# Two expert stages around an attention: scatters, checks and attention batches placed earlier

### Which function is being tuned?

```python
x = x + 0.5 * ffn(layernorm(x))
x = x + attention(layernorm(x))      # per batch: relu(q), relu(k), v; v k^T, times q; divided; projected
x = x + 0.5 * ffn(layernorm(x))

def ffn(x):
    scores = x @ gate_w.T                           # 8 experts
    mult1, mult2, idx = sparse_mixer_top2(scores)   # two experts for each row and their weights
    for e in range(8):
        w_tok = mult1 * (idx[:, 0] == e) + mult2 * (idx[:, 1] == e)
        h = silu(x @ w1[e].T) * (x @ w3[e].T)       # 512 wide
        out = out + w_tok[:, None] * (h @ w2[e].T)
    return out

def sparse_mixer_top2(scores):
    # m1, m2: the best two scores; for each of them
    factor = max(abs(scores), m)
    mask = (m - scores) / factor > 0.02             # masked out of the softmax
    ...
```

### What was edited?

In the prologue the batches of stage 0 are routed in groups of 1, 1, 1, 2, 3 and not 1, 2, 2, 3, and the scatters of batch 0 stand right behind the routing of batch 0, with the rstd of loads 5, 6 and 7 before and between them. Both stages look for full tiles after two batches already (M0 = 2), and one tile is then released. Its rows are loaded ahead of the weights of tiles 1 to 3. The table steps after batches 4 and 5 and the routing of the last group move from the prologue, or from early half steps, to half steps 6 to 19; scatters of the last group move from half steps 9 to 14, and pads from 14 to 19. Stage 1 begins one step earlier (STEP0[1] 43, not 44), and attention batches 4 to 7 stand 7 half steps apart. ScalarE's copy of the absolute scores is gone: the factor is max(-S, top), worked out on VectorE tile by tile.

```diff
--- before.py
+++ after.py
@@ -28,7 +28,7 @@
 BL = NB // NL
 
 
-GROUPS = ((1, 2, 2, 3), (1,) * NB)
+GROUPS = ((1, 1, 1, 2, 3), (1,) * NB)
 TG = 3 * TPB
 
 
@@ -62,9 +62,9 @@
 
 
 
-CHECKS = tuple(tuple((m, full_after(m)) for m in ms) for ms in ((3, 4, 5), (3, 4, 5, 6, 7)))
+CHECKS = tuple(tuple((m, full_after(m)) for m in ms) for ms in ((2, 3, 4, 5), (2, 3, 4, 5, 6, 7)))
 EARLY = tuple(c[-1][1] for c in CHECKS)
-M0 = 3
+M0 = 2
 
 
 def before_check(f, m):
@@ -85,8 +85,8 @@
 
 
 
-STEP0 = (4, 44)
-START = (54, 57, 60, 63, 74, 82, 90, 98)
+STEP0 = (4, 43)
+START = (54, 57, 60, 63, 70, 77, 84, 91)
 WOVEN = GROUPS[0][-1]
 END = 2 * (STEP0[1] + NS + 2)
 AHEAD = 4
@@ -166,7 +166,6 @@
         shift2 = sb("shift2", [P, NT])
         xnT = sb("xnT", [C, 2, TB])
         S = sb("S", [P, NT, E])
-        Sabs = sb("Sabs", [P, NT, E])
         top = sb("top", [P, TG, 8])
         top_at = sb("top_at", [P, TG, 8], U32)
         gap = sb("gap", [P, TG, K, E])
@@ -451,9 +450,11 @@
 
             def step(f, c, half):
                 if half == 0 and c == -AHEAD:
-                    for i in range(AHEAD):
+                    load_weights(f, 0)
+                    load_rows(f, 0)
+                    for i in range(1, AHEAD):
                         load_weights(f, i)
-                if half == 0 and 0 <= c + AHEAD < AHEAD:
+                if half == 0 and 0 < c + AHEAD < AHEAD:
                     load_rows(f, c + AHEAD)
                 if half == 0 and AHEAD <= c + AHEAD < ALWAYS:
                     load_tile(f, c + AHEAD)
@@ -546,7 +547,7 @@
                        allow_small_or_imprecise_dtypes=True)
             g.iota(spare_row[:], [[P, NS]], base=SPARE_AT - (NS - SPARE) * P, channel_multiplier=0,
                    allow_small_or_imprecise_dtypes=True).then_inc(consts_ready, 1)
-            for n in range(3, NL):
+            for n in range(3, 5):
                 load_rstd(n)
             g.memset(head_mask[:], 1.0)
             g.memset(vv[:, :, :, C:VW], 1.0).then_inc(pool_own, 1)
@@ -566,9 +567,12 @@
             pool.wait_ge(pads_cleared, 1)
             g.iota(pad_rows[:, :, C:C + 1].bitcast(I32), [[P, E + SPARE], [0, 1]], base=K * T,
                    channel_multiplier=1).then_inc(consts_ready, 1)
+            load_rstd(5)
             for b in range(NB - WOVEN):
                 for j in range(TPB):
                     scatter(0, b, j)
+                if b < 2:
+                    load_rstd(6 + b)
 
             def step(f, c, half):
                 if half == 1 and 0 <= c - 1 < ALWAYS:
@@ -585,7 +589,7 @@
                         scatter(1, t // TPB, t % TPB)
                 return stage
 
-            rest = [(lambda b=b, j=j: scatter(0, b, j), 9 + TPB * (b - NB + WOVEN) + j)
+            rest = [(lambda b=b, j=j: scatter(0, b, j), 14 + TPB * (b - NB + WOVEN) + j)
                     for b in range(NB - WOVEN, NB) for j in range(TPB)]
             weave(step, rest,
                   (scatter_group(3), 20), (scatter_group(2), 19), (scatter_group(1), 18), (scatter_group(0), 17),
@@ -603,13 +607,14 @@
                                                 scale=r[:, t:t + 1])
                 last.then_inc(ready, 1)
 
-            def xn(b, f=1):
+            def xn(b, f=1, tiles=range(TPB)):
 
                 act.wait_ge(shift_ready, NL + b + 1 if f else b // BL + 1)
-                for t in range(TPB * b, TPB * (b + 1)):
+                for t in (TPB * b + j for j in tiles):
                     last = nc.scalar.activation(xrow[:, :, t, 0:C], X[:, t:t + 1, :].broadcast_to([P, K, C]),
                                                 ACT.Identity, bias=shift[:, t:t + 1], scale=rstd[:, t:t + 1])
-                last.then_inc(xn_ready, 1)
+                if tiles.stop == TPB:
+                    last.then_inc(xn_ready, 1)
 
             def xnT_copy(b, f=1):
                 act.wait_ge(xnT_ps_ready, NB * f + b + 1)
@@ -622,8 +627,7 @@
                 if f:
                     act.wait_ge(gap_ready, len(GROUPS[0]))
                 ps = scores_ps if f else scores0_ps[b % 2]
-                copy(S[:, TPB * b:TPB * (b + 1), :], ps)
-                copy(Sabs[:, TPB * b:TPB * (b + 1), :], ps, ACT.Abs).then_inc(S_ready, 1)
+                copy(S[:, TPB * b:TPB * (b + 1), :], ps).then_inc(S_ready, 1)
 
             def routing_tanh(b, f=1):
 
@@ -634,23 +638,24 @@
 
 
             xn(0, 0)
-            xn(1, 0)
+            xn(1, 0, range(0, 1))
             xnT_copy(0, 0)
-            xn(2, 0)
+            xn(1, 0, range(1, TPB))
             scores_copy(0, 0)
             xnT_copy(1, 0)
+            xn(2, 0)
+            scores_copy(1, 0)
+            xnT_copy(2, 0)
+            routing_tanh(0, 0)
             for b in range(3, NB):
                 xn(b, 0)
-                scores_copy(b - 2, 0)
-                xnT_copy(b - 1, 0)
-                if b == 3:
-                    routing_tanh(0, 0)
-                if b == 6:
-                    routing_tanh(2, 0)
-            scores_copy(NB - 2, 0)
-            xnT_copy(NB - 1, 0)
+                if b > 5:
+                    routing_tanh((2, 4)[b - 6], 0)
+                scores_copy(b - 1, 0)
+                xnT_copy(b, 0)
+                if b == 4:
+                    routing_tanh(1, 0)
             scores_copy(NB - 1, 0)
-            routing_tanh(4, 0)
 
             def x_copy(f, c):
                 act.wait_ge(xT_ps_ready[f], c + 1)
@@ -722,9 +727,9 @@
                 first = nc.scalar.value_load(pad_tab[0:1, f, e:e + 1], min_val=0, max_val=XROWS - P)
                 nc.scalar.dma_start(sorted_rows[f][bass.ds(first, P), :], pad_rows[:, e, :]).then_inc(pads_written, 16)
 
-            rest = [(lambda: routing_tanh(NB - 1, 0), 6)]
+            rest = [(lambda: routing_tanh(NB - 1, 0), 11)]
             for e in range(E):
-                rest += [(lambda e=e: write_pad(0, e), 14 + e), (lambda e=e: write_pad(1, e), START[NB - 1] + 17 + e)]
+                rest += [(lambda e=e: write_pad(0, e), 19 + e), (lambda e=e: write_pad(1, e), START[NB - 1] + 17 + e)]
             weave(step, rest,
                   (routing_tanh, 14), (scores_copy, 12), (xnT_copy, 11), (xn, 10), (attT_copy, 7), (kv_copy, 4),
                   (q_copy, 4), (xn2T_copy, 3), (xn2_rows, 2))
@@ -765,7 +770,10 @@
                 dve.wait_ge(dve_own, own.next())
                 best = top[:, 0:n, 0:K].unsqueeze(3).broadcast_to([P, n, K, E])
                 v.tensor_tensor(gap[:, 0:n], S[:, rows].unsqueeze(2).broadcast_to([P, n, K, E]), best, ALU.subtract)
-                v.tensor_tensor(factor[:, 0:n], Sabs[:, rows].unsqueeze(2).broadcast_to([P, n, K, E]), best, ALU.max)
+
+                for t in range(n):
+                    v.scalar_tensor_tensor(factor[:, t], S[:, rows.start + t:rows.start + t + 1, :].broadcast_to([P, K, E]),
+                                           -1.0, top[:, t, 0:K].unsqueeze(2).broadcast_to([P, K, E]), ALU.mult, ALU.max)
                 for t in range(n):
                     last = v.max_index(top_at[:, t, :], top[:, t, :], S[:, rows.start + t, :])
                 last.then_inc(dve_own, 1)
@@ -1063,35 +1071,55 @@
             for n in range(1, 5):
                 load_stats(n)
                 load_shift(n - 1)
+            load_stats(5)
             route_top(0, 0)
+            load_shift(4)
             route_choose(0, 0)
-            load_shift(4)
             route_count(0, 0)
             place_rows(0, 0)
             place_sums(0, 0)
             slot_rows(0, 0)
-            for n in range(5, NL):
-                load_stats(n)
-                if n > 5:
-                    load_shift(n - 1)
-            load_shift(NL - 1)
-            for b in (2, 4):
-                route_top(b, 0)
-                route_choose(b, 0)
-                route_count(b, 0)
-                place_rows(b, 0)
-                known(b, 0)
-                place_sums(b, 0)
-                slot_rows(b, 0)
-                for m in ((3,), (4, 5))[b // 2 - 1]:
-                    early_places(0, m)
-                    early_tables(0, m)
+            load_shift(5)
+            route_top(1, 0)
+            route_choose(1, 0)
+            load_stats(6)
+            route_count(1, 0)
+            place_rows(1, 0)
+            known(1, 0)
+            place_sums(1, 0)
+            slot_rows(1, 0)
+            route_top(2, 0)
+            early_places(0, 2)
+            route_choose(2, 0)
+            early_tables(0, 2)
+            load_shift(6)
+            route_count(2, 0)
+            load_stats(7)
+            place_rows(2, 0)
+            known(2, 0)
+            place_sums(2, 0)
+            slot_rows(2, 0)
+            route_top(4, 0)
+            early_places(0, 3)
+            route_choose(4, 0)
+            early_tables(0, 3)
+            load_shift(7)
+            route_count(4, 0)
+            place_rows(4, 0)
+            known(4, 0)
+            place_sums(4, 0)
+            slot_rows(4, 0)
+
+            def early(m):
```

(46 more changed lines are left out.)

### What did one profiled run look like?

One profiled execution on the slowest core, in us unless ns is written; L12 is line 12 of the kernel. 1 busy time (PEld: TensorE's weight loads), 2 busy tenths in 40 slices (PEclk: granted clock), 3 DMA queues, 4 the chain that ended last, 5 costly groups with the idle time before them and its releaser, 6 DMA issues.

```text
span 333.3 us, 7699 instructions
## 1 busy us (share of the span) xinstructions
PE 274.5 (82%) x2260; PEld 261.0 (78%) x2260; DVE 155.6 (47%) x710; ACT 136.8 (41%) x372; POOL 160.5 (48%) x200
## 2 busy tenths in 40 slices
PE   1662399999999999998675697997999999999930
PEld 0552398999999999997573587896999999999930
DVE  7678454222222547666754266174556322222352
ACT  4550233444444455653440444335453344444410
POOL 5277767753333443526876207347275433333330
PEclk9999999999999999999978599599999999999995
DMA  5998389876666784334128045343457856777743
GB/s 153 387 394 313 93 215 342 279 259 236 237 234 238 245 272 159 142 129 145 48 103 292 19 145 177 126 151 136 145 193 252 268 190 232 265 253 250 232 135 110
DMA packets 43448, 68.27 MB, mean 205 GB/s; under 512 B 5616, under 2 KB 29552, under 8 KB 43280
## 3 DMA queue, kind: packets, MB, share of 16 engines
q1 hardware_dynamic: 36688, 57.58, 50.4%
q0 software_dynamic: 4416, 9.12, 8.3%
q10 hardware_dynamic: 2304, 1.07, 1.1%
HBM read 16.79 MB, written 12.15 MB: 87 GB/s over the span
## 4 chain that ended last, share of the span: by engine, by line
PE 64%; issue 10%; DVE 8%; POOL 7%; ACT 5%; DMA 4%; SPq 1%; ACTq 1%; DVEq 0%; POOLq 0%
PE bank L1254 36%; PE bank L1264 14%; POOL sorted_rows L506 4%; PE bank L1305 2%; PE bank L1236 2%; DMA Y<-results 2%; ACT xrow L610 2%; PE bank L1139 1%; POOL rstd L499 1%; POOL results L513 1%; ACT xn L602 1%; PE bank L1320 1%; DVE stats L742 1%; DVE hT L951 1%; PE bank L1345 1%
## 5 line engine op out<-in xcount | busy, mean ns | idle before, releaser
L1254 PE MATMUL bank<-xT,w 128*128 128x128 f32 x1184 | 152.6, 284 | 1.1 <-ACT xT L597 0.6
L1254 PEld LDWEIGHTS bank<-xT,w 128*128 128x128 f32 x1184 | 144.7, 199 | 3.0 <-ACT xT L597 1.6
L513 POOL DMA_INDIRECT results<-y,xg x74 | 72.1, 974 | 111.1 <-ACT y L666 104.5
L951 DVE TENSOR_TENSOR hT<-bank,silu 128x512 f32<-128x512 f32 x74 | 50.9, 688 | 108.1 <-PE bank L1254 103.5
L1264 PE MATMUL bank<-w_sb,hT 128*128 x592 | 78.7, 276 | 0.7 <-ACT y L666 0.7
L1264 PEld LDWEIGHTS bank<-w_sb,hT 128*128 128x128 f32 x592 | 72.7, 193 | 1.7 <-issue 1.3
L506 POOL DMA_INDIRECT sorted_rows<-xrow,slot x64 | 62.0, 969 | 20.2 <-issue 17.9
L597 ACT ACTIVATE silu<-bank 128x512 f32<-128x512 f32 x74 | 44.1, 596 | 36.7 <-PE bank L1254 36.2
L666 ACT ACTIVATE y<-bank,xg 128x128 f32<-128x128 f32 x74 | 27.1, 366 | 39.5 <-PE bank L1264 33.7
L597 ACT ACTIVATE xT<-bank 128x128 f32<-128x128 f32 x74 | 20.4, 276 | 41.9 <-PE bank L1236 41.5
L499 POOL TENSOR_TENSOR rstd<-var_eps,minus_half 128x2 f32<-128x2 f32 x24 | 16.9, 704 | 27.0 <-DVE var_eps L749 26.5
(11 more groups left out here) (134 smaller groups left out, 231.3 us busy)
## 6 DMA issues: line engine op xcount, KB each, us to landing
w<-w_all SPq DMA_DIRECT2D x74, 512.0 KB, 3.3
xg<-sorted_rows SPq DMA_DIRECT2D x74, 65.0 KB, 2.6
w_all<-w_in SPq DMA_DIRECT2D x2, 2048.0 KB, 13.3
Y<-results SPq DMA_DIRECT2D x16, 256.0 KB, 3.3
w_sb<-w_in SPq DMA_DIRECT2D x1, 2048.0 KB
results<-y,xg POOLq DMA_INDIRECT x74, 2.9
sorted_rows<-pad_rows ACTq DMA_DIRECT2D x16, 65.0 KB
X<-x_in SPq DMA_DIRECT2D x8, 128.0 KB, 3.0
```

What stands on the lines that cost most here:

```text
L513: g.indirect_dma_start(out=results[f], out_offset=bass.IndirectOffsetOnAxis(ap=xg[f][:, s, C:C + 1].bitcast(I32), axis=0), in_=y[f][:, s, ...
L951: v.tensor_tensor(hT[:, c % PR, :], up_ps[:], silu[:, c % PR, :], ALU.mult).then_inc(hT_ready[f], 1)
L1254: last = mm(ps[:, cols], w13[f][:, c % WR, i, cols], xT[:, c % PR, :], start=True, stop=True)
```

### What were the times without the change?

| | us |
|---|---|
| median of 3 runs | 337.83 (337.77 to 338.43) |
| the profiled execution | 335.07 |
| span of its trace | 333.3 |
| TensorE busy (PE) | 274.5 (82%) |
| TensorE weight load (PEld) | 261.0 (78%) |
| VectorE busy (DVE) | 155.6 (47%) |
| ScalarE busy (ACT) | 136.8 (41%) |
| GpSimd busy (POOL) | 160.5 (48%) |

### What did the forecast say?

It took the kernel as bound by TensorE once the first expert stage runs, and before that by a chain through GpSimd. 5 us at the start plus 2.5 between the stages gave 337.8 - 7.5 = 330.3 us, range 326.3 to 334.3.

### Did it help?

The edit saved 2.9% of the run time.

| | before | after |
|---|---|---|
| median, us | 337.8 (334.94 to 338.43, 4 runs) | 327.12 (326.51 to 328.78, 4 runs) |
| ratio after / before | | 0.9708, 95% interval 0.9642 to 0.9773 |
| the profiled execution, us | 335.07 | 326.51 |
| span of its trace, us | 333.3 | 324.7 |

What follows compares the result with a forecast made beforehand.

Steps and rivals of the forecast that it cites:

- 5 us were booked: Start, from tile 1 on: TensorE is full and batch waits behind have slack, so 5 us gained there.
- the first scatter 4.7 us earlier: Prologue: scatters start behind the first routing, 5.4 us earlier, less some 0.7 for one more stats group.
- tile 0 might come near 30 us: First expert tile: earlier scatters, and eight needed not twelve, could bring it near 30 us; not all booked.
- the 8.8 us that the prediction's steps add up to: Tile 0's last scatter: about 4.7 us earlier start, 5.1 for four fewer scatters, less about 1 for rstd.
- the rows of tile 1: Start: tile 1 still needs batch 2, whose last scatter gains 4.7 less two rstds, some 3 us.
- two table steps of 1.25 us: Between tile 0 and tile 1: two table steps now lie there, each a round trip of 1.25 us.
- all waits behind tile 1 have slack: After tile 1: TensorE is full and all batch waits have slack, so the 5 us gained is kept.
- 2.5 us were booked: Between the stages: earlier second stage and closer last attention batches take out idle time, booked at 2.5 us.
- at most one tile, 2.9 us: Between the stages: cap on the gain from the earlier step and closer batches, one tile of 25 matmuls.
- 9.3 us of idle time: Between the stages: TensorE busy 23.70 of 33 us; the gain was to come out of these idle us.
- 7.5 us were forecast: Whole kernel: 5 us at the start plus 2.5 us between the stages, 337.8 to 330.3 us.
- The way to the other side: Schedule: VectorE and sync queue stall, TensorE idles, clock falls; gain lost and 2 us more, 340; slower 0.06.

### Why the prediction came near, and which of its terms were off

**What made the kernel faster.** The largest part is the distance of attention batches 4 to 7, 7 half steps and not 8 (the first of them 11 half steps behind batch 3 before, 7 now). This one line, put alone into the kernel before, took it from 333.2 us (three runs, 330.6 to 335.4) to 328.9 us (four runs, 327.6 to 329.4); the recorded ratio is 0.9791, interval 0.9728 to 0.9855. In the whole time it is so worth 4 to 7 us, and 5.3 us in the stretch where it acts. The line also moves batches 4 to 7 earlier, by 4, 5, 6 and 7 half steps; whether the closer batches or their earlier place gives the time was not separated, and "distance" stands for both. An expert tile is 128 rows of one expert, its first work on TensorE is a transpose of its rows, and the start of that transpose dates the tile (tiles 0 to 36 are stage 0, 37 to 73 stage 1). The stretch from tile 34 to tile 58 holds the end of expert stage 0, the last attention batches and the first half of stage 1. It was measured, in one trace each, for kernels that differ in one part of the change alone ("new prologue and check" is all of the change but its two lines of schedule):

| part | from, us | to, us | difference |
|---|---|---|---|
| distance of the batches | 117.87 (kernel before) | 112.53 | -5.3 |
| distance of the batches | 119.81 (new prologue and check) | 114.35 | -5.5 |
| distance of the batches | 116.51 (new prologue and check, earlier step) | 111.72 | -4.8 |
| stage 1 one step earlier | 119.81 (new prologue and check) | 116.51 | -3.3 |
| stage 1 one step earlier | 114.35 (and the new distance) | 111.72 | -2.6 |
| new prologue and check after two batches | 117.87 (kernel before) | 119.81 | +1.9 |
| new prologue and check after two batches | 112.53 (and the new distance) | 114.35 | +1.8 |

From the kernel before to the changed one, a part at a time, these are -5.3, +1.8 and -2.6 us, -6.15 in all. That sum comes out by arithmetic, since each kernel of the row is the start of the next difference. What supports the sizes is that each part came out alike in other company, within 0.1 us for the prologue and within 0.7 us for the distance and the step. What the prologue gains at the start comes on top, 3.0 us in the trace of the changed kernel, and 0.5 us goes again behind the last tile.

**How the distance acts.** In the kernel before TensorE stops three times between the stages for over 2 us, waiting for a batch's chain through VectorE, GpSimd and ScalarE, or for the first rows of stage 1; its clock is granted at 0.57 from 180 to 192 us. (It is also low from 168 to 172 us, 0.64, and from 208 to 216 us, 0.57.) Timeline of TensorE in the kernel before (start us, us, instruction, idle before and what ended it), and the row of the low stretch (busy us of PE, PEld, DVE, ACT, POOL, granted clock, DMA share, GB/s):

```profile
167.59 0.69 PE L1297 MATMUL bank<-ident,xn 128*128 128x128 f32 x2 [2.75 <-ACT xn L602]
...
182.73 0.48 PE L1236 MATMUL bank<-ident,xg 128*128 128x128 f32 x1 [2.54 <-DMA xg<-sorted_rows]
...
185.50 0.69 PE L1126 MATMUL bank<-ident,xrow 128*128 128x128 f32 x2 [2.29 <-ACT xrow L610]
...
187.61 3.62 PE L1254 MATMUL bank<-xT,w 128*128 128x128 f32 x16
...
194.53 1.95 PE L1254 MATMUL bank<-xT,w 128*128 128x128 f32 x16
```

```profile
180.00:192.00 12.00, 5.89 (x27) 4.95 (x26) 4.35 (x16) 3.64 (x10) 3.60 (x5) 0.57 0.25 69
```

The sixteen matmul rows of one tile's gate and up take 3.62 us behind these waits and 1.95 us once the clock is back: both levels, 1.2 and 2.4 GHz, in two lines. With the distance alone changed, one wait over 2 us is left, of 2.10 us:

```profile
174.89 0.18 PE L1187 MATMUL bank<-is_full,ones_b 128*128 128x1 bf16 x1 [2.10 <-DVE new_full L878]
```

Five of 1.3 to 1.9 us are there beside it; the idle time of the stretch falls by 3.6 us (18.17 to 14.57) and its busy time by 1.7 us. With the whole change it is much the same: one wait of 2.44 us, one of 1.65 us right behind it, and four more of 1.3 to 1.65 us spread over the stretch. Timeline of TensorE in the changed kernel:

```profile
174.09 0.18 PE L1215 MATMUL bank<-is_full,ones_b 128*128 128x1 bf16 x1 [2.44 <-DVE new_full L886]
...
175.94 0.69 PE L1325 MATMUL bank<-ident,xn 128*128 128x128 f32 x2 [1.65 <-ACT xn L606]
...
192.47 0.44 PE L1325 MATMUL bank<-ident,xn 128*128 128x128 f32 x2 [1.65 <-ACT xn L606]
...
211.12 0.44 PE L1325 MATMUL bank<-ident,xn 128*128 128x128 f32 x2 [1.47 <-ACT xn L606]
```

Over the stretch 3.3 us of idle time go, and 2.9 us of busy time, as the granted clock rises from 0.91 to 0.95; it still falls three times, to 0.60, 0.60 and 0.66 over 4 us each (from 176, 192 and 212 us). The Trainium skill, page "TensorE: Matmul & The Clock Gate", section "Part 1: The HAM clock gate", says that "the default state is throttled, and activity releases the throttle"; the rows agree, 3.62 us behind the waits and 1.95 us after a stretch of work. That the clock is a cost of its own was not isolated: 40 matmuls put into these waits to keep TensorE at work lasted 11.8 us, part of them at the low clock themselves, and made the kernel 1.2% slower (interval 0.2 to 2.1%), although the clock was at 1.00 for 20 us from the second half of them on.

**The start: 5 us were booked, 3.0 came, and in other runs less.** The prediction had the first scatter 4.7 us earlier; it was 5.6 us (19.61 to 13.99). It said tile 0 might come near 30 us; it came at 31.74 and not 38.35. The last scatter that tile 0 needs started 9.95 us earlier (33.73 to 23.78), more than the 8.8 us that the prediction's steps add up to, but it took 5.44 us to land and not 2.27: the prediction left the landing as it was, and these 3.2 us are why tile 0 led by 6.6 us only.

The prediction named what would take the lead away again, the rows of tile 1 and two table steps of 1.25 us between tile 0 and tile 1. The steps cost about that: tile 1 stood 7.1 us behind tile 0, and 4.4 before, 2.7 us more. With the load order changed so that no wait for rows was left ahead of tile 1, it still stood 7.1 us behind, so the table steps do it alone. Another 0.9 us went from tile 1 to tile 2, where the clock was granted at 0.58 in the changed kernel and had no term in the prediction: the sixteen gate and up rows of tile 1 took 3.51 us there and 2.52 before, and those of tile 2 took 1.95 us in both. The changed kernel, then the kernel before:

```profile
39.55 3.51 PE L1282 MATMUL bank<-xT,w 128*128 128x128 f32 x16 [0.37 <-ACT xT L601]
```

```profile
43.56 2.52 PE L1254 MATMUL bank<-xT,w 128*128 128x128 f32 x16
```

So the lead fell from 6.6 to 3.0 us within two tiles.

One part of the change has no term in the prediction, and without it the start gained nothing in the one trace taken: the rows of tile 0 are loaded ahead of the weights of tiles 1 to 3. With this order alone put back, tile 0 came at 35.39 us, tile 1 at 42.51 (42.77 in the kernel before) and tile 34 at 156.77, 1.7 us later than in the kernel before (155.10), and the ratio to the kernel before was 0.9823 (0.9744 to 0.9903) and not 0.9708.

The claim that all waits behind tile 1 have slack was wrong. The pads of stage 0, written five half steps later, now hold the sync queue for 4.4 us ahead of the rows of tile 13. The size is small: in the full change the lead went from 3.5 to 3.1 us from tile 10 to tile 14; in a kernel with the new prologue and the old schedule, where the queue waited 4.7 us, it went from 2.6 to 1.6 us, but TensorE's own wait for those rows was 0.22 us, and what took the rest is open. Three kernels with the same prologue and load order led by 0.6 to 1.5 us at tile 34, so 3.0 us is the high end of what the start gives.

**The middle: 2.5 us were booked, 6.15 came.** This is the term that failed most. The prediction allowed both lines of the schedule together at most one tile, 2.9 us. Starting stage 1 a step earlier measured about that by itself, 2.6 and 3.3 us. But the prediction read the two changes of the schedule as one and gave the closer batches no term of their own, which is worth 4.8 to 5.5 us here. The limit of one tile was drawn from 9.3 us of idle time alone; the same stretch, 167 to 200 us, had a granted clock of 0.79, and that part of the loss was not counted. In the other direction it missed that the new prologue and the check after two batches lengthen this stretch by 1.8 to 1.9 us. By which wait they do so was not isolated.

**The sum.** 7.5 us were forecast, 10.7 us measured by the medians and 8.6 us by the traces: 3.0 at the start, 6.15 in the middle, less 0.5 at the tail. That 330.3 us came within 3.2 us of the 327.12 measured is in part luck: the start was booked 2.0 us too high and the middle 3.65 us too low, and the two misses partly cancel. The way to the other side, a stall of VectorE and the sync queue with a lower clock, came true in small: the pads did stall the sync queue, and the new prologue with the old schedule was no faster than the kernel before (ratio 1.0019, interval 0.9986 to 1.0052).

### What carries over to other kernels?

Where several stages are woven in one fixed order, price each knob of that order by itself: here the earlier stage, the closer batches and the new prologue with its earlier release of tiles gave about -3, -5 and +2 us in the same stretch. In a stretch with a granted clock under 1.00 count the lost time as idle time plus the busy time that the clock adds, and not as idle time alone. And a first tile that comes 6.6 us earlier is worth only what the second tile keeps of it: look for what was moved in between. Price the order of the first loads too: with the old one the lead at tile 34 was gone in the one trace taken.

### What did the runs show of the hardware?

The last scatter that tile 0 needs landed 5.44 us after its start in the changed kernel (start 23.78 us) and 2.27 us in the kernel before (start 33.73 us). Weights were being loaded on the other queue beside the first, with a DMA share of 0.81 from 22 to 28 us; beside the second the share was 0.21 (33.73 to 36 us). The Trainium skill, page "DMA: Bandwidth & Descriptors", section "Queues, rings and completion order", says that each DMA engine takes turns between the queues for which it has work, a packet at a time; by that rule a transfer beside full queues lands later. No run here isolates it.

The same kernel's executions differed by 2 to 5 us on one core (the kernel with the new prologue and the old schedule 334.6 to 337.9 us, with mean granted clocks from 0.942 to 0.949; the kernel before 330.6 to 335.4 us in one set, 0.954 to 0.971). A difference of one per cent between two single traces of this kernel proves nothing yet; what one part of the change did to the length between the same two tiles, taken in two or three pairs of kernels, did agree within 0.7 us.
